# Attention and quantised feed-forward: exponentials over three PSUM banks and a single output accumulator

**Trace summary.** The page is one execution under the profiler, slowest core; times in us unless marked ns, Lnnn a source line. Parts: engine busy times, 40 slices in busy tenths (PEclk is TensorE's granted clock), DMA queues, the critical chain, the costliest instruction groups (busy, mean ns, idle before and its releaser), DMA issues.

```text
span 2189.9 us, 27033 instructions; the slowest of 8 cores (2161.9 to 2189.9 us)
## 1 busy us (share of the span) xinstructions
PE 1909.5 (87%) x8960; PEld 681.4 (31%) x8960; DVE 1274.6 (58%) x1534; ACT 1473.7 (67%) x1571; POOL 521.3 (24%) x452
## 2 busy tenths in 40 slices
PE   5698999868888888877777899999999999999998
PEld 2343333334443344222112222222222222224443
DVE  4574877847777776388888488767623322202223
ACT  7562444324333333999999999999999999981000
POOL 0000001447666675021211022211112111210000
PEclk9899999889999999999999999999999999999999
DMA  6742211386666665255656389787745645512331
GB/s 165 228 127 72 79 63 54 104 270 210 181 186 199 193 192 164 88 182 182 217 178 226 122 252 297 236 273 209 216 89 183 192 146 178 164 44 68 116 116 63
DMA packets 155497, 357.09 MB, mean 163 GB/s; under 512 B 49886, under 2 KB 74466, under 8 KB 153058
## 3 DMA queue, kind: packets, MB, share of 16 engines
q1 hardware_dynamic: 136866, 300.55, 43.1%
q0 software_dynamic: 18496, 54.81, 9.2%
HBM read 208.24 MB, written 146.93 MB: 162 GB/s over the span
## 4 chain that ended last, share of the span: by engine, by line
ACT 50%; PE 26%; DMA 11%; DVE 8%; POOL 3%; issue 2%; SPq 0%; DVEq 0%; POOLq 0%; ACTq 0%
ACT pt L722 47%; PE P L617 8%; PE P L498 7%; PE P L476 4%; DMA wnat<-wg 3%; POOL wdq L410 3%; PE P L633 2%; DMA wnat<-wu 2%; DVE amx L925 2%; DVE wnat L880 2%; ACT gtmp L728 2%; DMA wnat<-wd 2%; DVE sE L871 2%; DMA v_scr<-vst 2%; PE P L559 2%
## 5 line engine op out<-in xcount | busy, mean ns | idle before, releaser
L722 ACT ACTIVATE pt<-P,scbc 128x1024 bf16<-128x1024 f32 x1024 | 1051.0, 1419 | 0.7 <-PE P L574 0.7
L572 PE MATMUL P<-ktq 64*128 64x512 bf16 x1024 | 381.9, 373 | 126.7 <-ACT pt L722 51.8
L598 PE MATMUL P<-pt,vpair 128*128 128x512 bf16 x1024 | 398.9, 390 | 0.5 <-ACT pt L722 0.4
L574 PE MATMUL P<-ktq 64*128 64x512 bf16 x1024 | 396.6, 388 | 0.0
L600 PE MATMUL P<-pt,vpair 128*128 128x512 bf16 x1024 | 388.6, 379 | 0.0
L559 PE MATMUL P<-x_q,wT 128*128 128x512 bf16 x1536 | 354.3, 388 | 0.0
L572 PEld LDWEIGHTS P<-ktq 64*128 64x128 bf16 x1024 | 95.0, 93 | 603.0 <-issue 603.0
L702 ACT ACTIVATE eb<-P 128x1024 f32<-128x1024 f32 x96 | 98.4, 1025 | 251.8 <-PE P L559 217.2
L1060 DVE COPY ev<-P 128x1024 f32<-128x1024 f32 x32 | 39.2, 1224 | 286.1 <-PE P L600 286.1
L559 PEld LDWEIGHTS P<-x_q,wT 128*128 128x128 bf16 x1536 | 150.6, 100 | 172.7 <-issue 14.6
L402 POOL TENSOR_TENSOR wnat<-wnat,sFx 128x1024 f32<-128x1024 f32 x72 | 137.5, 1910 | 209.4 <-DVE sFx L875 208.7
(11 more groups left out here) (103 smaller groups left out, 2187.7 us busy)
## 6 DMA issues: line engine op xcount, KB each, us to landing
gin<-t_scr SPq DMA_DIRECT2D x96, 512.0 KB, 7.7
up_scr<-eb SPq DMA_DIRECT2D x48, 512.0 KB, 5.0
gate_scr<-eb SPq DMA_DIRECT2D x48, 512.0 KB, 4.0
gin<-gate_scr SPq DMA_DIRECT2D x48, 512.0 KB, 4.6
t_scr<-gout SPq DMA_DIRECT2D x48, 512.0 KB, 2.9
gout<-up_scr SPq DMA_DIRECT2D x48, 512.0 KB, 8.8
t_scr<-gtmp SPq DMA_DIRECT2D x48, 512.0 KB, 5.8
v_scr<-vst SPq DMA_DIRECT2D x32, 384.0 KB, 4.1
```

The source lines that it names most:

```text
L572: pe.matmul(sc[:, 0:QB], b[0:64, j * 128:(j + 1) * 128], b[0:64, q0:q0 + QB], start=True, stop=True, tile_position=(0, 0))
L574: pe.matmul(sc[:, QB:2 * QB], b[64:128, j * 128:(j + 1) * 128], b[64:128, q0:q0 + QB], start=True, stop=True, tile_position=(64, 0)).then_ ...
L598: pe.matmul(acc[:, 0:QB], vb[:, j, 0:128], pt[j % 4][:, 0:QB], start=(j == 0), stop=(j == NK - 1))
L722: act.activation(pt[j % 4], (P0, P1)[j % 2], AF.Exp, bias=scbc[:, 8 + pp:9 + pp], scale=0.125)._wait_ge(S_("score_pe"), g + 1) \
```

**Timings so far.**

- time, median of 3: 2185.36 us (2185.14 to 2231.7)
- the profiled execution's own time: 2191.03 us
- its span, slowest core (core 3): 2189.9 us
- spans of the eight cores: 2161.9 to 2189.9 us
- TensorE (PE) busy: 1909.5 us, 87%
- VectorE (DVE) busy: 1274.6 us, 58%
- ScalarE (ACT) busy: 1473.7 us, 67%
- GpSimd (POOL) busy: 521.3 us, 24%
- chain that ended last, by engine: ACT 50%, PE 26%, DMA 11%, DVE 8%, POOL 3%

**Task.**

```python
# x [4, 4096, 1024], 16 heads of 64, feed-forward width 3072
def attn(x):                       # after layernorm
    q, k, v = x @ Wq.T + bq, x @ Wk.T + bk, x @ Wv.T + bv     # split to heads
    q, k = apply_rope(q, k)
    scores = einsum('bhqd,bhkd->bhqk', q, k) / 8
    return (softmax(scores) @ v).merge_heads() @ Wo.T + bo

def ffn(x):                        # weights 4 bit by blocks of 32; act_qdq: 16 bit, one scale for
    x = act_qdq(x)                 # the whole tensor, from max |x|
    up = act_qdq(x @ lpbq_dequant(w_up).T)
    gate = act_qdq(x @ lpbq_dequant(w_gate).T)
    sig = fixed_qdq_u16(sigmoid(gate))
    gate = act_qdq(gate * sig)
    o = act_qdq(gate * up)
    return o @ lpbq_dequant(w_down).T

xn = layernorm(x)
y = x + attn(xn) * silu(ffn(xn))
```

**Patch.** The PSUM is one tensor of eight banks. The scores lie in two sets of three banks (SC), and the accumulator is the last two banks (P3) for every block. A unit is one head's scores of one key tile, 512 columns; the 256 units of a head pair are cut into 84 groups of three and two groups of two, and a group may reach over the end of a block. ScalarE takes one exponential for each group. There are six buffers for its output. The products follow the groups in order, but the first product of a block comes at the earliest three groups after that with the last unit of the block before; products that were held back follow at up to six a group. The gate pass takes five tiles a block from block 1, the product pass four from block 11, the output pass seven from block 24.

```diff
--- before.py
+++ after.py
@@ -36,9 +36,12 @@
 NTG = S // 512
 NUG = 2 * NI
 
-GATE_AT, GATE_N = 1, 6
-PROD_AT, PROD_N = 9, 4
-OUT_AT, OUT_N = 22, 6
+GATE_AT, GATE_N = 1, 5
+PROD_AT, PROD_N = 11, 4
+OUT_AT, OUT_N = 24, 7
+GATE_END, PROD_END, OUT_END = (a + -(-NP // n) for a, n in
+                               ((GATE_AT, GATE_N), (PROD_AT, PROD_N), (OUT_AT, OUT_N)))
+PT = 6
 
 
 def build_core():
@@ -103,6 +106,7 @@
     sE = sb("sE", [128, 128], F32)
     sFx = sb("sFx", [128, 128], F32)
     mrow = sb("mrow", [1, 256], F32)
+    srow = [sb(f"srow{i}", [128, 8], F32) for i in range(2)]
 
 
     Z0, Z1, Z2, Z3, Z4 = 65536, 32768, 49152, 32768, 22528
@@ -139,14 +143,14 @@
 
     ktq = [at(f"ktq{i}", [128, S + TOK], BF16, o0 + i * 24576) for i in range(2)]
     vpair = [at(f"vpair{i}", [128, NK, 192], BF16, o0 + 12288 + i * 24576) for i in range(2)]
-    pt = [at(f"pt{i}", [128, 2 * QB], BF16, o0 + 49152 + i * 2048) for i in range(4)]
+    pt = [at(f"pt{i}", [128, 3 * QB], BF16, o) for i, o in
+          enumerate((o0 + 49152, o0 + 52224, o4 + 8192, o4 + 11264, o4 + 14336, o4 + 17408))]
     ev = [at(f"ev{i}", [128, 2 * QB], F32, o0 + 57344 + i * 4096) for i in range(2)]
     o_attn = at("o_attn", [128, ND, TOK], BF16, o1)
     gin = [at(f"gin{i}", [128, PW], F32, o3 + i * 4096) for i in range(4)]
     gout = [at(f"gout{i}", [128, PW], F32, o3 + 16384 + i * 4096) for i in range(4)]
     gtmp = [at(f"gtmp{i}", [128, PW], F32, o4 + i * 4096) for i in range(2)]
-    rbc = [at(f"rbc{i}", [128, QB], F32, o4 + 12288 + i * 2048) for i in range(2)]
-    srow = [at(f"srow{i}", [128, 8], F32, o4 + 16384 + i * 32) for i in range(2)]
+    rbc = [at(f"rbc{i}", [128, QB], F32, o) for i, o in enumerate((o0 + 55296, o4 + 20480))]
 
     obf = [at(f"obf{i}", [128, PW], BF16, o3 + 16384 + i * 2048) for i in range(4)]
     ogr = [at("ogr0", [128, NI, 512], BF16, o3), at("ogr1", [128, NI, 512], BF16, o0 + 24576)]
@@ -156,8 +160,9 @@
     gsl = [at(f"gsl{i}", [128, D], F32, o0 + 49152 + i * 4096) for i in range(2)]
     yb = [at(f"yb{i}", [128, D], F32, o0 + 57344 + i * 4096) for i in range(2)]
 
-    ps = lambda n: nc.alloc_psum_tensor(n, [128, 1024], F32).ap()
-    P0, P1, P2, P3 = ps("P0"), ps("P1"), ps("P2"), ps("P3")
+    psum = nc.alloc_psum_tensor("psum", [128, 4096], F32).ap()
+    P0, P1, P2, P3 = (psum[:, i * 1024:(i + 1) * 1024] for i in range(4))
+    SC = [psum[:, i * 1536:(i + 1) * 1536] for i in range(2)]
     sEb = [sE[:, 32 * i:32 * i + 32] for i in range(4)]
     sFb = [sFx[:, 32 * i:32 * i + 32] for i in range(4)]
 
@@ -195,6 +200,30 @@
             return (wu, wg)[k // NI][j * 128:(j + 1) * 128, :]
         r, c = divmod(k, 3)
         return wd[r * 128:(r + 1) * 128, c * 1024:(c + 1) * 1024]
+
+
+    groups = []
+    for pp in range(PAIRS):
+        us = [(pp * NQ + qb, j, h) for qb in range(NQ) for j in range(NK) for h in range(2)]
+        for n in [3] * (len(us) // 3 - 1) + [2, 2]:
+            groups.append(us[:n])
+            us = us[n:]
+    NGR_A = len(groups)
+    group_of = {un: G for G, gr in enumerate(groups) for un in gr}
+    first_group = [group_of[ci, 0, 0] for ci in range(NBLK)]
+
+
+    pv_at, pending = [[] for _ in range(NGR_A + 4)], []
+    for G in range(NGR_A + 4):
+        pending += groups[G] if G < NGR_A else []
+        while pending and len(pv_at[G]) < 6:
+            ci = pending[0][0]
+            if ci >= 1 and G < group_of[ci - 1, NK - 1, 1] + 3:
+                break
+            pv_at[G].append(pending.pop(0))
+
+
+    tiles = lambda ci, at_, n: range(n * (ci - at_), min(NP, n * (ci - at_ + 1)))
 
 
     def reduce_and_spread(eng, name, col, n, row, src_off, m, dst):
@@ -327,12 +356,12 @@
             if ci % NQ == 0 and 1 <= ci // NQ and ci // NQ + 1 < PAIRS:
                 sp.wait_ge(S_("pv_done"), ci)
                 load_pair(ci // NQ + 1)
-            if 0 <= ci - GATE_AT < NP // GATE_N:
-                for t in range(GATE_N * (ci - GATE_AT), GATE_N * (ci - GATE_AT + 1)):
+            if GATE_AT <= ci < GATE_END:
+                for t in tiles(ci, GATE_AT, GATE_N):
                     store_t1(t)
                     if t + 4 < NP:
                         load_gate(t + 4)
-            if 0 <= ci - PROD_AT < NP // PROD_N:
+            if PROD_AT <= ci < PROD_END:
                 if ci == PROD_AT:
                     sp.wait_ge(S_("t1_max"), NP)
                     for k in range(4):
@@ -340,18 +369,18 @@
                     for t in range(4):
                         load_t1_up(t)
                     reduce_and_spread(sp, "m4", nrm[:, 2:3], 1, 2, 11, 2, scbc[:, 6:8])
-                for t in range(PROD_N * (ci - PROD_AT), PROD_N * (ci - PROD_AT + 1)):
+                for t in tiles(ci, PROD_AT, PROD_N):
                     store_t2(t)
                     if t + 4 < NP:
                         load_t1_up(t + 4)
-            if 0 <= ci - OUT_AT < NP // OUT_N:
+            if OUT_AT <= ci < OUT_END:
                 if ci == OUT_AT:
                     for k in range(2):
                         sp.wait_ge(S_(f"t2_out{k}"), 16 * NP // 2)
                     for t in range(4):
                         load_t2(t)
                     reduce_and_spread(sp, "m5", nrm[:, 3:4], 1, 3, 14, 2, scbc[:, 16:18])
-                for t in range(OUT_N * (ci - OUT_AT), OUT_N * (ci - OUT_AT + 1)):
+                for t in tiles(ci, OUT_AT, OUT_N):
                     store_o(t)
                     if t + 4 < NP:
                         load_t2(t + 4)
@@ -564,43 +593,42 @@
                     w_transpose(place["d", down_beside(k)])
 
 
-        def scores(g):
-            ci, j = divmod(g, NK)
-            b = ktq[(ci // NQ) % 2]
-            q0 = S + (ci % NQ) * QB
-            sc = (P0, P1)[j % 2]
-            pe.matmul(sc[:, 0:QB], b[0:64, j * 128:(j + 1) * 128], b[0:64, q0:q0 + QB],
-                      start=True, stop=True, tile_position=(0, 0))
-            pe.matmul(sc[:, QB:2 * QB], b[64:128, j * 128:(j + 1) * 128], b[64:128, q0:q0 + QB],
-                      start=True, stop=True, tile_position=(64, 0)).then_inc(S_("score_pe"), 1)
-
-        def pair_ready(g):
-            if g % (NQ * NK) == 0:
-                pp = g // (NQ * NK)
+        def scores(G):
+            ci = groups[G][0][0]
+            if G == group_of[ci // NQ * NQ, 0, 0]:
+                pp = ci // NQ
                 pe.wait_ge(S_(f"pair_in{pp % 2}"), 48 * (pp // 2 + 1))
+            for k, (ci, j, h) in enumerate(groups[G]):
+                b = ktq[(ci // NQ) % 2]
+                q0 = S + (ci % NQ) * QB
+                hp = slice(64 * h, 64 * h + 64)
+                m = pe.matmul(SC[G % 2][:, k * QB:(k + 1) * QB], b[hp, j * 128:(j + 1) * 128],
+                              b[hp, q0:q0 + QB], start=True, stop=True, tile_position=(64 * h, 0))
+            m.then_inc(S_("score_pe"), 1)
+
+        def product(un):
+            ci, j, h = un
+            G = group_of[un]
+            k = groups[G].index(un)
+            vb = vpair[(ci // NQ) % 2]
+            if ci >= 1 and j == 0 and h == 0:
+                pe.wait_ge(S_("o_copied"), ci)
+            m = pe.matmul(P3[:, h * QB:(h + 1) * QB], vb[:, j, 64 * h:64 * h + 128],
+                          pt[G % PT][:, k * QB:(k + 1) * QB], start=(j == 0), stop=(j == NK - 1))
+            if j == NK - 1 and h == 1:
+                m.then_inc(S_("pv_done"), 1)
 
         pe.wait_ge(S_("gu_copied"), 2 * NUG)
         pe.wait_ge(S_("wT_made"), NQ_W)
-        NG = NBLK * NK
-        pair_ready(0)
         scores(0)
         scores(1)
-        for g in range(NG):
-            ci, j = divmod(g, NK)
-            vb = vpair[(ci // NQ) % 2]
-            acc = (P2, P3)[ci % 2]
-            pe.wait_ge(S_("exp_done"), g + 1)
-            if g + 2 < NG:
-                pair_ready(g + 2)
-                scores(g + 2)
-            if j == 0 and ci >= 2:
-                pe.wait_ge(S_("o_copied"), ci - 1)
-            pe.matmul(acc[:, 0:QB], vb[:, j, 0:128], pt[j % 4][:, 0:QB],
-                      start=(j == 0), stop=(j == NK - 1))
-            m = pe.matmul(acc[:, QB:2 * QB], vb[:, j, 64:192], pt[j % 4][:, QB:2 * QB],
-                          start=(j == 0), stop=(j == NK - 1))
-            if j == NK - 1:
-                m.then_inc(S_("pv_done"), 1)
+        for G in range(NGR_A + 4):
+            if G < NGR_A:
+                pe.wait_ge(S_("exp_done"), G + 1)
+            if G + 2 < NGR_A:
+                scores(G + 2)
+            for un in pv_at[G]:
+                product(un)
 
 
         for it in range(NM + 1):
@@ -608,8 +636,10 @@
                 pd = (P2, P3)[it % 2]
                 if it % 4 == 0:
                     pe.wait_ge(S_(f"ogr_in{it // 4 % 2}"), 64 * (it // 8 + 1))
-                if it < 2:
-                    pe.wait_ge(S_("o_copied"), NBLK - 1 + it)
+                if it == 0:
+                    pe.wait_ge(S_("exp_done"), NGR_A)
+                elif it == 1:
+                    pe.wait_ge(S_("o_copied"), NBLK)
```

(40 more changed lines are left out.)

**After the run.** Change in run time: +0.75%.

The changed kernel takes 2201.42 us (median of 5) against 2185.36 us: the ratio is 1.0075, 95% interval 1.0049 to 1.0102. It is a little slower, where 2138 us was forecast. Its profiled execution took 2201.43 us. In some executions of every kernel here the cores of one die, or of both, run at a lower clock and the time is some per cent longer (2301.82 us in one of these five); ratios and profiles leave those out.

What follows compares the result with a forecast made beforehand. ScalarE's exponentials were taken to bound the kernel where the change acts. 2185.4 - 53 (exponentials) + 5 (block ends) + 3 (late copy) = 2140 us, set to 2138 for a fixed share nearer 0.17 us; range 2120 to 2160.

Steps and rivals of the forecast that it cites:

- The gain of the exponentials: ScalarE's exponentials, now 672 of 1536 and 16 of 1024 columns, take 998 us, 53 us less (47 to 58).
- The two costs of one: One exponential on ScalarE was put at 1.026 us for 1024 columns and about 1.46 us for 1536.
- The failed step: block ends: On TensorE, held products come six at a time and overrun the groups ready ahead; 31 block ends give back about 5 us.
- their overrun: Two doubled TensorE steps of 1.9 us at a block's end run 0.3 to 0.5 us over the two groups ready ahead.
- The other failed step: the late copy: VectorE must copy the single accumulator within about three groups, 4.4 us; lateness put at 3 us (0 to 15).
- mostly free in time: VectorE, near 80% busy at five gate tiles a block, mostly reaches the 1.22 us accumulator copy in time.
- The first product block: Behind the maximum's round trip, VectorE's accumulator copy may be late by some us; 3 us (0 to 15) put on it.
- The row of 286 us: Profile row cited for the accumulator copy: VectorE stood free for 286 us before its 32 copies.
- The strongest way to slower: VectorE, 88% busy in the gate pass, copies late in 22 blocks, 4 us each, giving 2230 us; slower had chance 0.03.

**Why the prediction was wrong.**

**The main cause.** The change traded two accumulators for one, and two kinds of waiting that this brought cost more than the wider exponentials saved. ScalarE stood 0.7 us before its exponentials on core 3 before, and 65.4 us after. Of this, 26 us (median of the cores 23) lie in the two blocks in which VectorE reached the accumulator late, and the rest (median 32 us) at the ends of blocks, where the products are held back. A core's stage gained 45 us (median) from its exponentials and lost 53 to these waits; on the slowest, core 3, it lost 65. With the hold cut from three groups to two, the second part fell to 1 to 4 us and the kernel took 0.9958 of the time before; with the maxima's round trips sent ahead of the other transfers too, it took 0.9872.

**The gain of the exponentials was nearly right.** It was put at 53 us (47 to 58); it was 45 in the changed kernel and 50 without the block-end waits. ScalarE's work from the first to the last exponential, less idle time, went from 1074 to 1029 us (medians of the cores), and to 1024 us where few waits broke its run. An exponential that follows a wait does not overlap the one before: it adds 1.54 us where one in an unbroken run adds about 1.43, and 47 times 0.11 us makes the 5 us between. The two costs of one were each read some 0.02 to 0.03 us too high: the busy time of a group counts the overlap with a tanh as its own. From start to start, 1024 columns take (1071.13 - 1064.08) / 7 = 1.007 us in this timeline of ScalarE before,

```profile
1064.08 7.47 ACT L722 ACTIVATE pt<-P,scbc 128x1024 bf16<-128x1024 f32 x7
1071.13 1.37 ACT L728 ACTIVATE gtmp<-gin 128x1024 f32<-128x1024 f32 x1
```

and 1536 columns 1.43 us after: an unbroken run of 21 took 30.25 us, the median time of one is 1.59 us, and (30.25 - 1.59) / 20 = 1.43. Both errors point the same way, so the difference, which the sum needs, was hardly touched: 1024 x 1.007 - 672 x 1.43 - 16 x 1.007 = 54 us. The stage shows 50 of it. The Trainium skill, "ScalarE: Activation LUTs", section "What ACT_TABLE_LOAD costs", gives 0.833 ns a column; the trace agrees, with (1.43 - 1.007) / 512 = 0.83.

**The failed step: block ends, 5 us (0 to 12) forecast, 32 measured (27 to 39).** After each block the products are held for three groups and then come six at a time, in two doubled steps. The forecast took a product at 0.22 us in the doubled steps, from a stretch in which TensorE was evenly busy. It counted their overrun, 0.3 to 0.5 us an end, and that held: where the clock stayed full, an end cost at most about 0.35 us, so up to 11 us in 31 ends. But its own overrun makes 9 to 16 us in 31 ends, not the 5 it put into the sum. It left out what comes before them. Around the two steps without products, at the end of block 1, TensorE was busy 3.65 of 6 us, the granted clock went from 0.99 to 0.52 (1.2 GHz), and six products took 2.74 us, where they take 1.47 at full clock. This hit 16 of the 29 block ends on core 3 that had no late copy; they cost 0.9 to 3.2 us each and 33 us together, of the 39 us that core lost outside its two longest waits. With scores repeated in the thin steps, which is only more work, the cost of the ends halved, from 32 to 17 us. The Trainium skill, "TensorE: Matmul & The Clock Gate", section "What's actually happening", says that a clock gate before the array is set by how busy the array has recently been; the trace agrees, with a granted clock at half after the thin steps and whole again after the catch-up.

**The other failed step: the late copy, 3 us (0 to 15) forecast, 23 measured (16 to 29).** The accumulator must be copied within about three groups, and the forecast took VectorE to be "mostly free in time". That held: at 29 ends of 31, on every core, TensorE did not wait for the copy. The first product block was named, and cost 3 to 12 us. The first output block was missed, and was the dearer one, 10 to 18 us. Its position, block 24, is a multiple of four, so the queue first waited for block 23 and issued 3 MB of the next head pair and 2 MB of tiles; the maximum's 0.5 KB behind them landed after 23.1 us. With the round trip and the first four tile loads issued ahead, it was there in time, and no wait over 3 us was left in that block. The Trainium skill, "DMA: Bandwidth & Descriptors", section "Queues, rings and completion order", says that descriptors on an engine are consumed in ring order; the 23.1 us of the 0.5 KB behind 5 MB agree. The row of 286 us that VectorE stood free before its 32 copies misled: it is a sum, and before the change a copy could be 20 us late at no cost (52 us after the last one, in blocks of 32), so no row showed lateness as a wait.

**The strongest way to slower** was put as 4 us late in each of 22 busy blocks. It named the right mechanism, TensorE standing in order before the next scores, and the wrong place: it came in two blocks, at 3 to 18 us each, not in the blocks that are busiest by VectorE's share.

**What stays open.** In block 11, the first of the product pass, waits of up to 10.7 us remained with the maximum's round trip issued first. There VectorE stood idle for 9 to 20 us and waited for tile loads that were issued behind the round trip; issuing them while the maximum is under way wasn't tried, nor were fewer tiles in that block. How the 32 us at block ends split is known only in part: repeated scores took away 15, but not all falls of the clock, so the clock's share is at least that; on core 3, the 33 us of the 16 ends with a fall, less 0.35 us each, would make it 27. And the same thin steps were followed by a fall at 16 ends of that core and by none at 13; no run shows what decides between them.

**What to carry to other kernels.**

When a buffer goes from two to one, its reader's slack falls from a block to a few steps: look for every place where the reader was late unseen, above all at the start of a pass, and price it there, not by its average load. Work that is held back on TensorE costs twice: once in the catch-up, and once more if the thin stretch before it drops the clock; hold it as briefly as the copy allows (here a hold of three groups cost 27 to 39 us of waits at block ends, and one of two groups 1 to 4). Send small round trips ahead of large loads on their queue, and not behind a wait for something else; but where the queue's engine waits out each step of the round trip, the loads behind it are late in turn (9.4 us before the first tile of block 11).

**What the runs showed of the hardware.**

TensorE does not have to be idle for its clock to fall: it fell after a stretch in which it was busy 3.65 of 6 us, with three matmuls of 64 rows in each of the last steps and waits of 0.3 and 0.8 us before them. And matmuls that only rewrite what they wrote can pay for themselves: up to two more in each thin step made the stage 13 us shorter. An exponential that reads three PSUM banks at once, while TensorE writes others, showed no cost beyond its columns: 1.43 us a step against 1.007 for two banks, 0.83 ns for each further column.
